# One-hot matrices of a graph's edges: stored by the score stage and loaded by the sum stage

## The chip, the cores and the metric

The kernel runs on one core of one Trainium2 chip. The metric is the device time of one execution in microseconds: the median of three runs of the kernel before is 6316.85 us (6315.42 to 6333.95).

The core has five engines that run side by side and meet at semaphores: TensorE (PE, with its weight loads shown as PEld), VectorE (DVE), ScalarE (ACT), GpSimd (POOL) and SyncE (SP), which here only issues DMAs. A DMA moves data between DRAM and the on-chip SBUF, spread over 16 DMA engines, and adds 16 to its semaphore when it has landed.

## The reference

The program is two layers of graph network and experts over 6250 nodes of 256 features. The change touches the first layer's gating graph, which has 131072 edges:

```python
h = (x_flat @ W_gat).reshape(M, HEADS, NUM_EXPERTS)
e = leaky_relu(a_src[src] + a_dst[dst], 0.2)
ee = exp(e - segment_max(e, dst, M)[dst])
alpha = ee / (segment_sum(ee, dst, M)[dst] + 1e-16)
agg = segment_sum(h[src] * alpha[:, :, None], dst, M)       # the graph sums
scores = layernorm(agg + b_gat) ...                          # choose 2 of 4 experts
out = sum over chosen experts e of g_e * (gelu(x @ W1[e] + b1[e]) @ W2[e] + b2[e])
```

## The kernel before

The edges have been sorted by destination in an earlier stage and cut into chunks of 128 edges, so that all edges of a chunk go to one tile of 128 nodes. For each chunk, `arr["lo"]` holds each edge's destination within the tile (0 to 127, one edge per partition), `arr["src"]` its source, and `arr["tile"]` the tile's number. There are 1088 chunks. The matrix with a row for each edge and a one in the column of its destination, 128 x 128, is the chunk's one-hot. It is a comparison of a row 0..127 with the column of `lo`. Multiplied by it, values per edge are summed per node; multiplied by its transpose, values per node are spread to the edges.

Two stages make it.

`graph_scores_and_experts` (the scores stage, 2402 to 3820 us) takes 272 steps of four chunks, in 17 groups of 16. In each step GpSimd issues four indirect gathers of 128 short rows by source (line 728, in the helper `gather_rows`); VectorE makes the one-hots of the next step into `OL`, one of two halves (line 1065); TensorE turns them (line 1099), ScalarE copies the turned ones to `OLT`, TensorE multiplies them with the tiles' values (line 1125), and VectorE adds (lines 1075 to 1078). In three of four steps TensorE also computes one expert for one tile of nodes (lines 1106 and 1113); VectorE adds its bias (line 1084) and SP stores it to `YE` (line 1002). The order on each engine is written out by hand; every wait is on a count.

After a softmax over the edges, `graph_sums` (the sums stage, 3941 to 4225 us) takes 68 steps of 16 chunks, four buffers deep, in 17 turns of a loop of four steps. VectorE makes sixteen one-hots in bf16 (line 1317, from a bf16 copy of `lo`, line 1304) and the weighted values `full` (line 1318). ScalarE and GpSimd split these f32 values into three bf16 parts, each of the engines waiting for the other: ScalarE rounds (1348), GpSimd subtracts (1371), ScalarE rounds (1354), GpSimd subtracts (1374), ScalarE rounds (1358). TensorE loads sixteen places into registers (line 1386), waits for the one-hots and the last part (1388, 1389) and does sixteen matmuls, each of a one-hot with 73 columns, adding at the chunk's place in PSUM (line 1391). `summed` then frees the buffer, for VectorE and ScalarE four steps on. SP has nothing to do in this stage.

Of the kernel before, what the change touches and what calls it, by code (L numbers as in the profile page):

```python
# [4 lines left out]
P = 128  # L5
# [937 lines left out]

def graph_scores_and_experts(nc, chunks, table, Q, arr, S, feats, own, XT1, YE, w1, w2, bias1, bias2, weights, consts):

# [13 lines left out]
    with ExitStack() as ctx:  # L959
        def sb(n, s, d=f32):  # L960
            return ctx.enter_context(nc.sbuf_tensor(f"es2_{n}", s, d))
# [5 lines left out]
        idx = sb("idx", [P, SLOTS, UNIT], i32)  # L967
        OL = sb("OL", [P, 2, UNIT, P], bf16)
        OLT = sb("OLT", [P, 2, UNIT, P])
# [10 lines left out]
        fetched = [sem(f"fetched{i}") for i in range(GROUP_TILES)]  # L980
        stored = [sem("stored0"), sem("stored1")]
        gathered = pool_dma_signals(nc, "es2", SLOTS)
# [10 lines left out]
        @block.sync  # L993
        def _(sp):
            def fetch(i, tile):
                sp.dma_start(xT[:, i].rearrange("p a c -> p (a c)"), XT1[bass.ds(tile * P, P), :]).then_inc(fetched[i], 16)

            def group(g, units, more):
                for v in range(units):
                    i, e = v // GE, v % GE  # L1000
                    sp.wait_ge(taken, g * UNITS + (v + 3))
                    sp.dma_start(YE[bass.ds((g * GROUP_TILES + i) * P, P), e * D:(e + 1) * D], y[:, v % 2, :]
                                 ).then_inc(stored[v % 2], 16)
                    if e == GE - 1 and i < more:
                        sp.wait_ge(hid, g * UNITS + (v + 1))
                        fetch(i, g * GROUP_TILES + (GROUP_TILES + i))

            for half in range(2):
                sp.sem_inc(stored[half], 16)
            with nc.allow_non_contiguous_dma("short vectors"):  # L1010
                for to, part in weights:
                    sp.dma_start(to, part).then_inc(held, 16)
            for i in range(GROUP_TILES):
                fetch(i, i)
            with sp.Fori(0, groups - 2) as g:
                group(g, UNITS, GROUP_TILES)
            group(groups - 2, UNITS, tail_tiles)
            group(groups - 1, tail_tiles * GE, 0)
            for half in range(2):
                sp.wait_ge(stored[half], 16 + 16 * (TILES + 1) * GE // 2)  # L1020

        @block.scalar
# [40 lines left out]
        def _(dve):  # L1063
            def one_hots(half, at):
                nc.vector.tensor_tensor(OL[:, half], rows(iota[:, :], UNIT), columns(arr["lo"][:, at], P),
                                        ALU.is_equal).then_inc(hot, 1)

            def group(g, units):
                for s in range(GROUP):
                    half, slot = s % 2, s % SLOTS  # L1070
                    at = bass.ds((g * GROUP + s) * UNIT, UNIT)
                    one_hots(1 - half, bass.ds((g * GROUP + (s + 1)) * UNIT, UNIT))
                    dve.wait_ge(queried, g * GROUP + (s + 2))
# [22 lines left out]
        def _(pe):  # L1096
            def turn(half):
                for k in range(UNIT):
                    last = nc.tensor.transpose(OT[half][:, k, :], OL[:, half, k, :], identb[:, :])  # L1099
                last.then_inc(turned, 1)  # L1100
# [16 lines left out]
            def group(g, units, name):  # L1117
                for s in range(GROUP):
# [11 lines left out]
                    pe.wait_ge(hot, g * GROUP + (s + 2))  # L1130
                    turn(1 - half)
                    u = unit_of(s)
# [14 lines left out]
            pe.wait_ge(hot, 1)  # L1147
            turn(0)
            pe.wait_ge(held, 16 * len(weights))
# [110 lines left out]

def graph_sums(nc, chunks, AGG, arr, EX, feats, consts):

# [7 lines left out]
    assert steps * STEP == chunks and steps % DEEP == 0  # L1270
    iotab = consts["iotab"]
    G = GH * GE
# [4 lines left out]
    assert T <= 7 * PER + 1 and PER == 7  # L1277
    places = arr["tile"].shape[1]
    with ExitStack() as ctx:
# [9 lines left out]
        OL = sb("OL", [P, DEEP, STEP, P], bf16)  # L1289
        lob = sb("lob", [P, places], bf16)  # L1290
# [3 lines left out]
        hot, weighted, copied, high, lessened, middle, left, low, summed, cleared, placed, taken = (  # L1294
            sem(n) for n in ("hot", "weighted", "copied", "high", "lessened", "middle", "left", "low", "summed", "cleared",
                             "placed", "taken"))
        block = ctx.enter_context(nc.Block())

        @block.vector
        def _(dve):  # L1300
            V = nc.vector
            V.memset(zero[:], 0.0)
            V.memset(W[:, :, :, 3 * C:wide], 1.0).then_inc(cleared, 1)
            V.tensor_copy(lob[:], arr["lo"][:])
            V.tensor_scalar(bank[:], arr["tile"][:], 37, None, ALU.mult).then_inc(placed, 1)
# [6 lines left out]
            with dve.Fori(0, steps // DEEP) as t:  # L1312
                for s in range(DEEP):
                    at = bass.ds(t * (DEEP * STEP) + s * STEP, STEP)

                    dve.wait_ge(summed, t * DEEP + (s + 1))
                    V.tensor_tensor(OL[:, s], rows(iotab[:, :], STEP), columns(lob[:, at], P), ALU.is_equal).then_inc(hot, 1)
                    V.tensor_tensor(full[:, s, :, 0:G].rearrange("p k (h e) -> p k h e", h=GH),
                                    feats[:, at, :].rearrange("p k (h e) -> p k h e", h=GH),
                                    EX[:, 0:GH, at].rearrange("p h c -> p c h").unsqueeze(3).to_broadcast(  # L1320
                                        [P, STEP, GH, GE]), ALU.mult).then_inc(weighted, 1)
# [55 lines left out]
        def _(pe):  # L1377
# [1663 lines left out]
def build(nc, ins, out):  # L3041
# [6 lines left out]
    TAB = wide("TAB", ROWS, GH * GE + GH)  # L3048
    XT1, YE = wide("XT1", ROWS, D), wide("YE", ROWS, GE * D)
    G = GH * GE  # L3050
    w1 = (CHUNKS1 + P - 1) // P * P
    w2 = (CHUNKS2 + P - 1) // P * P
    with ExitStack() as ctx:
# [23 lines left out]
        if True:  # L3077
            with ExitStack() as inner:
# [4 lines left out]
                with ExitStack() as expert:  # L3083
                    held, items = first_expert_weights(nc, expert, *(i["L0_ffn_" + n] for n in ("W1", "b1", "W2", "b2")))
                    clear(nc, "cs2", [scores[:], feats[:, CHUNKS2:CHUNKS2 + UNIT, :]])
                    graph_scores_and_experts(nc, CHUNKS2, TAB[0:N, :], ADST, arr, S, feats, own, XT1, YE, *held, items, c)
# [3 lines left out]
                graph_sums(nc, CHUNKS2, AGG, arr, scores, feats, c)  # L3090
                gates(nc, AGG, ROW, GATE, i["L0_ffn_b_gat"], i["L0_ffn_ln_gamma"], i["L0_ffn_ln_beta"], c)
# [47 lines left out]
```

## Time and profile before

| | |
|---|---|
| timed runs, median | 6316.85 us |
| profiled execution | 6279.98 us, its span 6278.2 us |
| busy over the span | PE 4614.3 us, POOL 3662.5, DVE 3505.0, ACT 2718.2 |
| scores stage, POOL gathers (L728) | x1088, 1064.5 us |
| sums stage, DVE one-hots (L1317) | x68, 2948 ns each, 200.4 us |
| sums stage, PE matmuls (L1391) | x1088, 138.2 us |

The profile records one execution. A row gives an instruction's line, engine, what it writes and reads, and its length; "idle before" is time in which the engine stood, and the arrow names what ended that. PEq or PEldq is TensorE's sequencer, the part that loads registers and waits for semaphores. PEclk is the granted clock of TensorE as a share of 2.4 GHz. A row of the busy times by window has the window and its length, then busy us and number of instructions of PE, PEld, DVE, ACT and POOL, then PEclk, the DMA engines' busy share and GB/s. A row of the groups by line has xcount | busy us, mean ns of one | idle us before them and what ended it. In the program's names `es_` are tiles of the scores stage, `ev_` of the sums stage, and `fe_w` the experts' weights.

### The profile page before, as it was taken

How to read it: one execution, taken by the hardware profiler on the slowest of the kernel's cores; microseconds unless marked ns; L12 is line 12 of the kernel's file. 1: busy time of each engine (PE TensorE's matmuls, PEld its weight loads, DVE VectorE, ACT ScalarE, POOL GpSimd, SP SyncE). 2: the span in 40 equal slices, each digit the busy share in tenths (PEclk: the TensorE clock that was granted, in tenths of full speed). 3: DMA queues.
4: the chain of work that ended last, by engine and by line, in shares of the span. 5: the costliest groups of instructions: out<-in, count | busy, mean ns of one | idle time of the engine just before them, and what ended most of it. 6: DMA issues, size and time to landing. Idle time of an engine off the chain costs nothing. (4 is left out here: it accounts for less than half of the span.)

```text
span 6278.2 us, 108428 instructions
## 1 busy us (share of the span) xinstructions
PE 4614.3 (73%) x26822; PEld 3663.9 (58%) x26823; DVE 3505.0 (56%) x7488; ACT 2718.2 (43%) x7490; POOL 3662.5 (58%) x3847
## 2 busy tenths in 40 slices
PE   5746666663699966888888883443388999889998
PEld 3434444442344445778887782331177888778787
DVE  7658888856666673222222226998444555555553
ACT  6622111110588732333332330442366666666665
POOL 3357777771577655777777772672455555545551
PEclk8968888876899997888888985555599999999999
DMA  3279999984466533111111111007633333333333
GB/s 115 77 210 310 309 306 305 309 288 96 137 194 196 168 112 77 32 31 32 32 31 32 32 31 10 0 0 249 194 100 102 102 104 103 103 101 102 105 102 73
DMA packets 466134, 787.10 MB, mean 125 GB/s; under 512 B 102040, under 2 KB 329512, under 8 KB 465627
## 3 DMA queue, kind: packets, MB, share of 16 engines
q0 software_dynamic: 155200, 394.25, 23.6%
q1 hardware_dynamic: 303483, 364.04, 18.2%
q10 hardware_dynamic: 7200, 26.22, 1.4%
q14 instruction: 187, 1.53, 0.1%
q8 instruction: 64, 1.05, 0.1%
HBM read 593.77 MB, written 203.28 MB: 127 GB/s over the span
## 5 line engine op out<-in xcount | busy, mean ns | idle before, releaser
L728 POOL DMA_INDIRECT es_got<-TAB,es_idx x1088 | 1064.5, 978 | 370.0 <-issue 315.7
L2684 POOL DMA_INDIRECT sx_got<-XN,sx_idx x833 | 799.4, 960 | 487.7 <-issue 244.7
L842 POOL DMA_INDIRECT es_got<-KV,es_idx x832 | 807.4, 970 | 269.3 <-issue 242.1
L2855 ACT ACTIVATE sx_hT<-sx_HP,se_bias,se_scale 128x128 f32<-128x128 f32 x1568 | 625.9, 452 | 479.4 <-PE sx_HP L2948 454.1
L923 PE MATMUL es_QP<-Q,es_OLT 128*128 x1664 | 552.0, 490 | 173.9 <-ACT es_OLT L882 173.9
L2739 DVE TENSOR_TENSOR sx_AGG<-sx_AGG,sx_SUMS 128x256 f32 x833 | 350.7, 421 | 527.7 <-issue 301.1
L1075 DVE COPY feats<-es_got 128x64 f32 (+1 forms) x272 | 54.6, 201 | 1046.3 <-DMA es_got<-TAB,es_idx 950.4
L1257 PE MATMUL ev_SP<-ev_W,ev_OL 128*128 128x264 f32 x1664 | 524.3, 438 | 54.3 <-DVE AGG L1240 23.7
L923 PEld LDWEIGHTS es_QP<-Q,es_OLT 128*128 128x128 f32 x1664 | 382.4, 241 | 292.3 <-issue 229.7
L2935 PE MATMUL sx_SUMS<-sx_got,sx_OL 128*128 128x256 bf16 x2499 | 373.1, 288 | 221.1 <-DVE sx_AGG L2739 159.6
L1106 PE MATMUL es_HP<-es_xT,fe_w 128*128 128x128 f32 x3200 | 506.9, 325 | 18.8 <-DMA es_xT<-XT 18.8
L1201 POOL TENSOR_TENSOR ev_W<-ev_got,S 128x1024 f32<-128x1024 f32 x208 | 409.0, 1969 | 141.1 <-PE ev_SP L1257 141.0
L1106 PEld LDWEIGHTS es_HP<-es_xT,fe_w 128*128 128x128 f32 x3200 | 478.6, 237 | 19.1 <-DMA fe_bias<-in_L_ffn_b_dram 19.1
L882 ACT ACTIVATE es_OLT<-es_OT 128x512 f32<-128x512 f32 x209 | 124.8, 597 | 839.9 <-PE es_OT L909 834.7
L1240 DVE TENSOR_TENSOR AGG<-AGG,ev_SP 128x264 f32 x832 | 357.1, 429 | 225.2 <-PE ev_SP L1257 168.5
L2935 PEld LDWEIGHTS sx_SUMS<-sx_got,sx_OL 128*128 128x128 bf16 x2499 | 238.0, 103 | 349.9 <-DVE sx_AGG L2739 203.9
L1257 PEld LDWEIGHTS ev_SP<-ev_W,ev_OL 128*128 128x128 f32 x1664 | 251.0, 189 | 327.4 <-DVE AGG L1240 302.9
L1028 ACT ACTIVATE es_OLT<-es_OT 128x512 f32<-128x512 bf16 x273 | 163.0, 597 | 635.2 <-PE es_OT L1099 635.2
L2948 PE MATMUL sx_HP<-sx_xT,se_w 128*128 128x128 f32 x3136 | 434.0, 284 | 1.4 <-ACT sx_hT L2855 0.9
L2948 PE MATMUL sx_HP<-sx_hT,se_w 128*128 128x128 f32 x3136 | 427.4, 281 | 0.0
L2948 PEld LDWEIGHTS sx_HP<-sx_xT,se_w 128*128 128x128 f32 x3136 | 405.2, 200 | 9.3 <-ACT sx_hT L2855 1.2
L3014 PE MATMUL sx_YP<-se_w,sx_hT 128*128 128x256 f32 x1568 | 408.2, 383 | 0.0
(432 smaller groups left out, 9511.6 us busy)
## 6 DMA issues: line engine op xcount, KB each, us to landing
VE<-es_got SPq DMA_DIRECT2D x208, 512.0 KB, 5.4
ev_got<-VE SPq DMA_DIRECT2D x208, 512.0 KB, 4.3
YE<-es_y SPq DMA_DIRECT2D x200, 128.0 KB
cb_y<-YE ACTq DMA_DIRECT2D x50, 512.0 KB, 5.2
es_got<-TAB,es_idx POOLq DMA_INDIRECT x1088, 2.4
sx_got<-XN,sx_idx POOLq DMA_INDIRECT x833, 3.1
es_got<-KV,es_idx POOLq DMA_INDIRECT x832, 4.7
KV<-pj_kv SPq DMA_DIRECT2D x49, 256.0 KB, 2.0
```

The source lines that it names most:

```text
L728: nc.gpsimd.indirect_dma_start(got[:, slot, k, :], None, table, bass.IndirectOffsetOnAxis(ap=idx[:, slot, k:k + 1].bitcast(u32), axis=0)). ...
L842: nc.gpsimd.indirect_dma_start(got[:, slot, k, :], None, table, bass.IndirectOffsetOnAxis(ap=idx[:, slot, k:k + 1].bitcast(u32), axis=0)). ...
L923: last = nc.tensor.matmul(QP[half][:, k, :], OLT[:, half, k, :], Q[:, bass.ds(tiles[k], 1), :].rearrange("p a d -> p (a d)"), start=True, ...
L1106: last = nc.tensor.matmul(HP[half][:, j, :], w1[:, e, c, j * P:(j + 1) * P], xT[:, i, c, :], start=(c == 0), stop=(c == 1), skip_group_che ...
L1201: nc.gpsimd.tensor_tensor(W[:, slot, :, 0:D].rearrange("p k (h d) -> p k h d", h=HEADS), got[:, slot].rearrange("p k (h d) -> p k h d", h= ...
L1240: nc.vector.tensor_tensor(a, a, SP[half][k][:, 0:total], ALU.add).then_inc(added, 1)
L1257: nc.tensor.matmul(SP[half][k][:, 0:total], OL[:, slot, k, :], W[:, slot, k, :], start=True, stop=True, skip_group_check=True).then_inc(su ...
L2684: nc.gpsimd.indirect_dma_start(got[:, j, :], None, table, bass.IndirectOffsetOnAxis(ap=idx[:, parity, j:j + 1].bitcast(u32), axis=0)).then ...
L2855: last = s_.activation(hT[l][:, slot, j, :], HP[l][:, j * P:(j + 1) * P], ACT.Relu, bias=se.bias[l][:, e, j:j + 1], scale=se.scale[l][:, e ...
L2935: last = mm(SUMS[(parity + v) % 2][:, k, :], OL[:, j, :], got[:, j, part * D:(part + 1) * D], start=(part == 0), stop=(part == PARTS - 1), ...
L2948: last = mm(HP[l][:, j * P:(j + 1) * P], se.w[l][:, e, c, j * P:(j + 1) * P], r, start=(c == 0), stop=(c == 1), skip_group_check=True)
L3014: last = mm(YP[v % 2][:, 0:D], hT[layers - 1][:, v % 2, c, :], se.w[2][:, v, c, :], start=(c == 0), stop=(c == 1), skip_group_check=True)
```

## The change

The scores stage keeps its one-hots. `OL` has four slots and not two; SP stores each step's four one-hots (128 rows of 1 KB) to a new DRAM tensor `HOT`, with a semaphore for each slot (`kept`), on which VectorE waits before it writes the slot again. The sums stage no longer makes one-hots, nor the bf16 copy of `lo`: SP loads each step's sixteen (512 KB, four pieces of 1 KB a partition) into the same four buffers, and TensorE waits for `fetched` where it waited for `hot`. Buffers, matmuls and values are the same.

```diff
-        OL = sb("OL", [P, 2, UNIT, P], bf16)
+        OL = sb("OL", [P, SLOTS, UNIT, P], bf16)
...
             def group(g, units, more):
-                for v in range(units):
+                for s in range(GROUP):
+
+                    sp.wait_ge(hot, g * GROUP + (s + 1))
+                    sp.dma_start(HOT[bass.ds((g * GROUP + s) * P, P), :], OL[:, s % SLOTS].rearrange("p k c -> p (k c)")
+                                 ).then_inc(kept[s % SLOTS], 16)
+                    v = unit_of(s)
+                    if v is None or v >= units:
+                        continue
                     i, e = v // GE, v % GE
                     sp.wait_ge(taken, g * UNITS + (v + 3))
...
-                    one_hots(1 - half, bass.ds((g * GROUP + (s + 1)) * UNIT, UNIT))
+                    dve.wait_ge(kept[(s + 1) % SLOTS], g * (GROUP // SLOTS * 16) + ((s + 1) // SLOTS * 16 + 16))
+                    one_hots((s + 1) % SLOTS, bass.ds((g * GROUP + (s + 1)) * UNIT, UNIT))
...
+        @block.sync
+        def _(sp):
+            with sp.Fori(0, steps // DEEP) as t:
+                for s in range(DEEP):
+
+                    sp.wait_ge(summed, t * DEEP + (s + 1))
+                    sp.dma_start(OL[:, s].rearrange("p (a k) c -> p a (k c)", a=PARTS_OF),
+                                 HOT[bass.ds((t * DEEP + s) * (PARTS_OF * P), PARTS_OF * P), :].rearrange("(a p) d -> p a d", p=P)
+                                 ).then_inc(fetched[s], 16)
...
-            V.tensor_copy(lob[:], arr["lo"][:])
...
                     dve.wait_ge(summed, t * DEEP + (s + 1))
-                    V.tensor_tensor(OL[:, s], rows(iotab[:, :], STEP), columns(lob[:, at], P), ALU.is_equal).then_inc(hot, 1)
...
-                    pe.wait_ge(hot, t * DEEP + (s + 1))
+                    pe.wait_ge(fetched[s], t * 16 + 16)
                     pe.wait_ge(low, t * DEEP + (s + 1))
```

On VectorE in the sums stage, the first two steps of the loop stood so before (`ev_OL` are the one-hots, `ev_full` the weighted values):

```order
L1304 CAST ev_lob<-c_lo 128x1160
L1305 TENSOR_SCALAR ev_bank<-c_tile 1x1160
L1307 TENSOR_SCALAR ev_bank<-ev_bank 1x1160
L1309 SCALAR_TENSOR_TENSOR ev_place<-c_tile,ev_bank 1x1160
...
L1317 TENSOR_TENSOR ev_OL<-iotab,ev_lob 128x2048
L1318 ISA
L1318 TENSOR_TENSOR ev_full<-feats,S 128x16x16
L1316 REGISTER_ALU
L1317 ISA
L1317 TENSOR_TENSOR ev_OL<-iotab,ev_lob 128x2048
```

And so they stand now:

```order
L1326 TENSOR_SCALAR ev_bank<-c_tile 1x1160
L1328 TENSOR_SCALAR ev_bank<-ev_bank 1x1160
L1330 SCALAR_TENSOR_TENSOR ev_place<-c_tile,ev_bank 1x1160
...
L1338 TENSOR_TENSOR ev_full<-feats,S 128x16x16
L1337 REGISTER_ALU
L1338 ISA
L1338 TENSOR_TENSOR ev_full<-feats,S 128x16x16
```

The cast and the one-hots are gone; the weighting is what is left on VectorE for each step.

On SP in the scores stage, from the group's first unit, before (`es_y` is an expert's result, `es_xT` the next tile's input):

```order
L1002 DMA YE<-es_y 128x256
L1001 REGISTER_ALU
L1002 ISA
L1002 DMA YE<-es_y 128x256
L1001 REGISTER_ALU
L1002 ISA
L1002 DMA YE<-es_y 128x256
```

And now (`es_OL` are the step's four one-hots):

```order
L1002 DMA HOT<-es_OL 128x512
L1008 ISA
L1009 ISA
L1009 DMA YE<-es_y 128x256
L1001 REGISTER_ALU
L1002 ISA
L1002 DMA HOT<-es_OL 128x512
L1008 REGISTER_ALU
L1009 ISA
L1009 DMA YE<-es_y 128x256
```

A store of one-hots stands ahead of each store of an expert's result, and a fourth one where the step has no expert.

## Rows read from the trace of the kernel before

**Rows 1.** Busy times by window, of the five engines, in five stretches.

```profile
600.00:1000.00 400.00, 264.16 (x1012) 192.21 (x1013) 333.81 (x398) 60.37 (x172) 302.63 (x312) 0.84 0.94 308
2300.00:2340.00 40.00, 26.53 (x156) 19.36 (x154) 32.83 (x144) 15.02 (x36) 21.88 (x61) 1.00 0.39 119
2412.00:2416.00 4.00, 0.00 (x0) 0.00 (x0) 0.00 (x0) 0.00 (x0) 0.94 (x1) 0.50 1.08 322
2600.00:3000.00 400.00, 339.16 (x2318) 319.47 (x2318) 104.93 (x371) 119.30 (x384) 305.22 (x312) 0.86 0.19 32
3960.00:4020.00 60.00, 31.54 (x250) 25.79 (x249) 60.00 (x31) 29.55 (x63) 49.03 (x31) 0.50 0.00 0
```

**Rows 2.** Groups by line, 3930 to 4240 us.

```profile
L1317 DVE TENSOR_TENSOR ev_OL<-iotab,ev_lob 128x2048 bf16<-128x2048 bf16 x68 | 200.4, 2948 | 0.4 <-DVEq L1311 0.4
L1374 POOL TENSOR_TENSOR ev_rest<-ev_rest,ev_W 128x384 f32<-128x384 f32 x68 | 146.7, 2157 | 48.5 <-ACT ev_W L1354 48.5
...
L1371 POOL TENSOR_TENSOR ev_rest<-ev_full,ev_W 128x384 f32<-128x384 f32 x68 | 74.0, 1088 | 135.2 <-ACT ev_W L1348 135.2
```

**Rows 3.** Instructions in order of time, from 4061 us: start, length, engine.

```profile
4061.13 2.98 DVE L1317 TENSOR_TENSOR ev_OL<-iotab,ev_lob 128x2048 bf16<-128x2048 bf16 x1
...
4062.68 2.19 POOL L1374 TENSOR_TENSOR ev_rest<-ev_rest,ev_W 128x384 f32<-128x384 f32 x1 [0.71 <-ACT ev_W L1354]
...
4064.04 1.11 DVE L1318 TENSOR_TENSOR ev_full<-feats,S 128x256 f32 x1
4064.83 1.08 POOL L1371 TENSOR_TENSOR ev_rest<-ev_full,ev_W 128x384 f32<-128x384 f32 x1
...
4065.07 2.98 DVE L1317 TENSOR_TENSOR ev_OL<-iotab,ev_lob 128x2048 bf16<-128x2048 bf16 x1
```

**Rows 4.** The same view at the end of the stage.

```profile
4211.35 2.03 PE L1391 MATMUL ev_SUMS<-ev_W,ev_OL 128*128 128x73 bf16 x16 [1.89 <-ACT ev_W L1358]
...
4212.29 0.90 POOL L1374 TENSOR_TENSOR ev_rest<-ev_rest,ev_W 128x384 f32<-128x384 f32 x1 [0.71 <-ACT ev_W L1354]
...
4213.15 0.89 POOL L1371 TENSOR_TENSOR ev_rest<-ev_full,ev_W 128x384 f32<-128x384 f32 x1
...
4214.72 2.04 PE L1391 MATMUL ev_SUMS<-ev_W,ev_OL 128*128 128x73 bf16 x16 [1.34 <-ACT ev_W L1358]
...
4218.11 2.03 PE L1391 MATMUL ev_SUMS<-ev_W,ev_OL 128*128 128x73 bf16 x16 [1.34 <-issue]
```

**Rows 5.** The same view at the start of the stage.

```profile
3941.64 0.89 DVE L1304 CAST ev_lob<-c_lo 128x1160 bf16<-128x1160 f32 x1
...
3945.78 2.29 DVE L1317 TENSOR_TENSOR ev_OL<-iotab,ev_lob 128x2048 bf16<-128x2048 bf16 x1 [0.43 <-DVEq L1311]
...
3949.07 2.30 POOL L1371 TENSOR_TENSOR ev_rest<-ev_full,ev_W 128x384 f32<-128x384 f32 x1 [135.19 <-ACT ev_W L1348]
...
3952.09 2.52 POOL L1374 TENSOR_TENSOR ev_rest<-ev_rest,ev_W 128x384 f32<-128x384 f32 x1 [0.72 <-ACT ev_W L1354]
...
3955.42 2.01 PE L1391 MATMUL ev_SUMS<-ev_W,ev_OL 128*128 128x73 bf16 x16 [9.83 <-ACT ev_W L1358]
```

**Rows 6.** TensorE's sequencer by line, four short windows: ns, first and last start.

```profile
L1389 PEldq EVENT_SEMAPHORE  x1: 51/51/51, 4203.3 to 4203.3; - x1
...
L1386 PEldq TENSOR_LOAD <-ev_place x1: 1108/1108/1108, 4205.8 to 4205.8; - x1
...
L1389 PEldq EVENT_SEMAPHORE  x1: 51/51/51, 4207.2 to 4207.2; - x1
...
L1386 PEldq TENSOR_LOAD <-ev_place x1: 1106/1106/1106, 4209.3 to 4209.3; - x1
```

**Rows 7.** DMA issues, whole span: KB each, median us from issue to landing.

```profile
ev_got<-VE SPq DMA_DIRECT2D x208, 512.0 KB, 4.3
...
fe_w<-in_L_ffn_W_dram SPq DMA_DIRECT2D x8, 512.0 KB, 6.7
```

**Rows 8.** The page, part 5: the copy that waits for the gathers.

```profile
L1075 DVE COPY feats<-es_got 128x64 f32 (+1 forms) x272 | 54.6, 201 | 1046.3 <-DMA es_got<-TAB,es_idx 950.4
```

More of the change, by code:

```diff
@@ L941, with graph_scores_and_experts @@
 GROUP_TILES = 3
-def graph_scores_and_experts(nc, chunks, table, Q, arr, S, feats, own, XT1, YE, w1, w2, bias1, bias2, weights, consts):
+def graph_scores_and_experts(nc, chunks, table, Q, arr, S, feats, own, XT1, YE, HOT, w1, w2, bias1, bias2, weights, consts):
     steps = chunks // UNIT
@@ L980, in graph_scores_and_experts @@
         fetched = [sem(f"fetched{i}") for i in range(GROUP_TILES)]
-        stored = [sem("stored0"), sem("stored1")]
+        stored, kept = [sem("stored0"), sem("stored1")], [sem(f"kept{i}") for i in range(SLOTS)]
         gathered = pool_dma_signals(nc, "es2", SLOTS)
@@ L1009, in _ @@
                 sp.sem_inc(stored[half], 16)
+            for slot in range(SLOTS):
+                sp.sem_inc(kept[slot], 16)
             with nc.allow_non_contiguous_dma("short vectors"):
@@ L1020, in _ @@
                 sp.wait_ge(stored[half], 16 + 16 * (TILES + 1) * GE // 2)
+            for slot in range(SLOTS):
+                sp.wait_ge(kept[slot], 16 + 16 * (steps // SLOTS))
         @block.scalar
@@ L1063, in _, with one_hots @@
         def _(dve):
-            def one_hots(half, at):
-                nc.vector.tensor_tensor(OL[:, half], rows(iota[:, :], UNIT), columns(arr["lo"][:, at], P),
+            def one_hots(slot, at):
+                nc.vector.tensor_tensor(OL[:, slot], rows(iota[:, :], UNIT), columns(arr["lo"][:, at], P),
                                         ALU.is_equal).then_inc(hot, 1)
@@ L1096, in _, with turn @@
         def _(pe):
-            def turn(half):
+            def turn(half, slot):
                 for k in range(UNIT):
-                    last = nc.tensor.transpose(OT[half][:, k, :], OL[:, half, k, :], identb[:, :])
+                    last = nc.tensor.transpose(OT[half][:, k, :], OL[:, slot, k, :], identb[:, :])
                 last.then_inc(turned, 1)
@@ L1130, in group @@
                     pe.wait_ge(hot, g * GROUP + (s + 2))
-                    turn(1 - half)
+                    turn(1 - half, (s + 1) % SLOTS)
                     u = unit_of(s)
@@ L1147, in _ @@
             pe.wait_ge(hot, 1)
-            turn(0)
+            turn(0, 0)
             pe.wait_ge(held, 16 * len(weights))
@@ L1258, in _, with graph_sums @@
                                          start=True, stop=True, skip_group_check=True).then_inc(summed, 1)
-def graph_sums(nc, chunks, AGG, arr, EX, feats, consts):
+def graph_sums(nc, chunks, HOT, AGG, arr, EX, feats, consts):
     STEP, DEEP = 4 * UNIT, 4
@@ L1270, in graph_sums @@
     assert steps * STEP == chunks and steps % DEEP == 0
-    iotab = consts["iotab"]
     G = GH * GE
@@ L1278, in graph_sums @@
     places = arr["tile"].shape[1]
+    PARTS_OF = STEP // UNIT
     with ExitStack() as ctx:
@@ L1289, in graph_sums @@
         OL = sb("OL", [P, DEEP, STEP, P], bf16)
-        lob = sb("lob", [P, places], bf16)
         bank, place = sb("bank", [1, places], i32), sb("place", [1, places], i32)
@@ L1293, in graph_sums @@
         SUMS = ctx.enter_context(nc.psum_tensor("ev2_SUMS", [P, 8, 512], f32))
-        hot, weighted, copied, high, lessened, middle, left, low, summed, cleared, placed, taken = (
-            sem(n) for n in ("hot", "weighted", "copied", "high", "lessened", "middle", "left", "low", "summed", "cleared",
+        weighted, copied, high, lessened, middle, left, low, summed, cleared, placed, taken = (
+            sem(n) for n in ("weighted", "copied", "high", "lessened", "middle", "left", "low", "summed", "cleared",
                              "placed", "taken"))
+        fetched = [sem(f"fetched{i}") for i in range(DEEP)]
         block = ctx.enter_context(nc.Block())
+        @block.sync
[6 more added lines that the diff above has]
+                                 ).then_inc(fetched[s], 16)
         @block.vector
@@ L3049, in build @@
     XT1, YE = wide("XT1", ROWS, D), wide("YE", ROWS, GE * D)
+    HOT = wide("HOT", CHUNKS2 // UNIT * P, UNIT * P, bf16)
     G = GH * GE
@@ L3085, in build @@
                     clear(nc, "cs2", [scores[:], feats[:, CHUNKS2:CHUNKS2 + UNIT, :]])
-                    graph_scores_and_experts(nc, CHUNKS2, TAB[0:N, :], ADST, arr, S, feats, own, XT1, YE, *held, items, c)
+                    graph_scores_and_experts(nc, CHUNKS2, TAB[0:N, :], ADST, arr, S, feats, own, XT1, YE, HOT, *held, items, c)
                 leaky(nc, S)
@@ L3089, in build @@
                 AGG = inner.enter_context(nc.sbuf_tensor("AGG2", [P, TILES + 1, GRAPH_COLS], f32))
-                graph_sums(nc, CHUNKS2, AGG, arr, scores, feats, c)
+                graph_sums(nc, CHUNKS2, HOT, AGG, arr, scores, feats, c)
                 gates(nc, AGG, ROW, GATE, i["L0_ffn_b_gat"], i["L0_ffn_ln_gamma"], i["L0_ffn_ln_beta"], c)
```

## The prediction

> **What bounds the kernel now.** I looked for the stretch of `graph_sums` in the busy times by window [rows 1]: from 3960 to 4020 us VectorE is busy for 60.00 of 60 us, TensorE for 31.54, the DMA engines not at all. Then the groups by line of the whole stage [rows 2]: 68 steps, in which VectorE's one-hot (L1317, 2948 ns, 200.4 us) is the largest item. GpSimd's two subtractions come next. They have the same shape, 128x384 f32, yet L1371 costs 1088 ns and L1374 costs 2157 ns, which is the thing to explain.
>
> The order of time does so [rows 3]. One step goes 4061.13 to 4065.07, 3.94 us. The one-hot starts at 4061.13 and runs to 4064.1. L1374 starts inside it, at 4062.68, and ends only at 4064.87, 0.76 us after the one-hot ends. L1318 starts at 4064.04, lasts 1.11 us, and ends 0.28 us after L1374. Where VectorE has nothing left to do [rows 4], L1374 takes 0.90 us and L1371 0.89 us; where nothing of GpSimd is under way [rows 5], the one-hot takes 2.29. L1371 then takes until 4065.90, and the next one-hot, started at 4065.07, is again 0.7 us longer than by itself. So the two engines take turns: each instruction of one stands while one of the other runs. The step is the sum of four turns, 2.28 + 0.76 + 0.28 + 0.75 = 4.07, less some 0.1 of overlap, and GpSimd's wait of 0.71 for ScalarE lies beside the one-hot. TensorE waits 1.9 us of each step for that.
>
> What comes next is visible in the last three steps, where no one-hot is left [rows 4]: TensorE's steps start at 4211.35, 4214.72 and 4218.11, so 3.38 us apart, and the last idle, 1.34 us, is put down to issue, not to ScalarE. It is made of 2.03 us for sixteen matmuls at half clock and then a register load of 1.1 us with its surroundings. At a turn of the loop (every fourth step) it is longer [rows 6]: from the end of the wait at 4203.3 to the next register load at 4205.8 are 2.5 us, elsewhere (4207.2 to 4209.3) 2.1. So a loop turn has 0.4 us more: 3.78.
>
> **The scores stage: what is added.** 272 stores of 128 KB, 128 rows of 1 KB; a wait of VectorE ahead of each one-hot on the store that left the same slot four steps before; and a wait of SP on the one-hot, ahead of each store. What is queued behind VectorE's wait is one step's copy, add, copy and expert add, and then TensorE's turn. The store of step s goes out on SP once the YE store of the step before it has gone, that is, about one step after its one-hot; its slot is wanted again three steps later. A step is four gathers, 312 gathers in 400 us [rows 1], so 5.13 us, and the slack is some 10 us against landings of 4.3 to 6.7 us for transfers four times as large [rows 7]. I cost the wait at nothing; if that cover were gone, each microsecond of lateness would cost up to 272 us.
>
> The bound of the stage is GpSimd's gathers: VectorE idles 950.4 us in the 272 steps for their landing [rows 8], but GpSimd has none to wait for. Do 25 GB/s more slow it? The nearest row is the other gather stage [rows 1]: 0.94 of the DMA engines' time and 308 GB/s there, 0.19 and 32 GB/s here, and 312 gathers cost 302.63 and 305.22 us busy in 400 us each. So traffic doesn't slow the issuing. Bounds: below, nothing to gain, since GpSimd's work is unchanged; above, one packet time ahead of each gather's landing wouldn't reach GpSimd at all, and for what I can't see I keep 0.05 us a step, 14 us. I take 0. What VectorE's and SP's longer instruction streams cost lies in their idle time.
>
> **The sums stage: what is removed and moved.** The one-hot goes from VectorE (68 times), and its cast of `lo`, 0.89 us, once. In its place SP loads 512 KB a step, four buffers deep, once `summed` frees one.
> - Steady part. VectorE then has L1318 alone, at most the 1.11 us of [rows 3]. GpSimd's round is 0.89 + 0.71 + 0.90 = 2.50 us [rows 4], up to 2.9 if it stands behind L1318 twice by 0.2. Both are under TensorE's 3.38, and both run ahead by up to four buffers, so what is late next is TensorE itself, and of it the register load. Between its first start, 3955.42 [rows 5], and its last, 4218.11 [rows 4], lie 67 intervals and 262.7 us. New: 51 x 3.38 + 16 x 3.78 = 232.9. Gain 29.8.
> - Start. Ahead of TensorE's first matmul [rows 5] the cast goes (0.7 of its 0.89 shows), the first one-hot that stands ahead of the first L1318 (2.2), and the turns that the first two subtractions lost (2.30 and 2.52 against some 1.0 each: 2.8, of which I take 2.6). Gain 5.5. The first load covers this only just: issued when `summed` is raised, about 3944.9 (the loop's first one-hot, 3945.78, less 0.2 and the cast's 0.7), it lands 4.3 us later by [rows 7], 3949.2, and TensorE would start at 3949.9. At 6.7 us it would be 1.6 us late.
> - The loads. Each is issued when TensorE ends step s-4 and wanted by step s, 1.35 + 3 x 3.48 = 11.8 us later, against 4.3 us for 512 KB in rows of 4 KB and 6.7 us for the experts' weights, 512 KB, of which half are in the same 1 KB pieces [rows 7], with several in flight. Rate: 512 KB in 3.48 us is 151 GB/s; the weights moved at 322 GB/s between 2412 and 2416 [rows 1]. Hidden. What it costs if not is a rival below.
>
> Sum: 0 - 29.8 - 5.5 = -35.3, bounds -28 (no start gain, some of GpSimd's turns left) to -38, and +14 from the scores stage. The profiled execution took 6279.98 us (span 6278.2), which is 36.9 below the median of the timed runs, 6316.85. So 6244.7 on its own terms, and against the median 6281.5; I predict 6281.
>
> A rule speaks to the heart of this. The Trainium skill, "GPSIMD Engine Reference", Specifications, has GpSimd's SBUF interfaces shared with VectorE, with contention for VectorE instructions of two SBUF inputs. L1317 and L1318 both are such, and the rows agree (0.90 against 2.19 us); by a reading in which L1374's 2.19 is its own cost nothing would be gained, the first rival. A rule speaks against the loads: "DMA: Bandwidth & Descriptors", Bandwidth, gives 0.95 us for 64 KB and 6.15 us for 1 MB, by which I estimate 3.4 us for 512 KB, hardly under TensorE's 3.48; the trace's 322 GB/s (1.6 us) is kinder. By the page the sum would stand, but with no margin.
>
> **Rivals.**
> - GpSimd's round is its own bound. L1371 + 0.71 + L1374 is 1.08 + 0.71 + 2.19 = 3.98, the whole step [rows 3], so with the one-hot gone nothing would move in the steady part. For: GpSimd never waits for anything but the 0.71. Against: 0.90 and 0.89 the moment VectorE stops. Time: 6316.85 - 5.5 = 6311. Chance 0.08.
> - The loads bound the stage (the other sign). Place: `fetched` ahead of each sixteen matmuls. It decides from a pitch of 3.93 us, 133 GB/s. If in effect one load were under way at a time, the pitch would be 4.3 and 0.33 to issue, 4.65: 68 x (4.65 - 3.93) = +49, less the start's 5.5: 6360; at 6.7 it would be +190. For: 1 KB pieces landed at 6.7. Against: those were sixteen transfers in a burst at 322 GB/s, and four buffers allow 11.8 us. Chance 0.06.
> - TensorE's clock rises. It is granted 0.50 (1.2 GHz) now with TensorE busy 31.54 of 60 us; in the projecting stage it has 1.00 (2.4 GHz) with 26.53 of 40 [rows 1]. TensorE would be busy 2.03 of 3.48, 58%, in between. For: 66% is near. Against: there the matmuls are f32 ones of 256 columns, here 73 columns of bf16, and in the last steps, closer together, the clock stayed. Price: at most half of 2.03 goes, step 2.47; GpSimd's round at 2.5 to 2.9 then binds, say 2.7: 68 x 0.78 = 53 more, 6228. Chance 0.08.
> - The scores stage slows by 0.05 to 0.15 us a step through the stores: 14 to 41 us, 6295 to 6322. Against: the equal pace of the two gather stages [rows 1]. Chance 0.07.
>
> **How the numbers follow.** My forecast has 0.71, its own range 6268 to 6295. About 0.3%, 19 us, is what a measurement of this kernel tells from no change. Faster than 6298: nearly all of my forecast (0.70), the clock (0.08), a little of the scores rival (0.02): 0.80. Slower than 6336: the loads, and the tail of the timed runs' own spread (they reach 6334): 0.08. The rest, 0.12, is the same. The range takes in GpSimd's rival and most of the scores rival, and part of the way to the clock: 6240 to 6320.
>
> **What would show it.** Right: 68 L1374-like rows near 0.9 to 1.1 us; TensorE's starts 3.38 apart and 3.78 at a loop turn, idle put down to issue; first matmul 8.3 us after the place where the cast started, not 13.8; the stage some 35 us shorter; gathers still 312 in 400 us. Wrong: TensorE waiting for the loads, or starts 3.9 apart with L1374 still over 2 us, or a clock above 0.5 there, or VectorE waiting ahead of the one-hots in the scores stage.

## The result, and the profile after

The changed kernel takes 6274.35 us, the median of 13 runs (6228.88 to 6297.52); the kernel before 6316.85 us, again of 13 (6294.88 to 6343.85). The two medians lie 42.5 us apart. The ratio of the two sets of runs is 0.9925, with a 95% interval of 0.99 to 0.9951, which is 47 us less, between 31 and 63. The forecast was 6281, 35 less. Timed again on another chip the ratio was 0.9937 (0.9904 to 0.9971). The profiled execution took 6241.31 us, its span 6239.5, which is 38.7 below the span before. That difference is a sum of gains and losses in several stages, and only one of them is touched by the change. The runs vary by more than the effect; two traces of each kernel, cut into stages, separate the two:

| stage, and how it is bounded in the trace | before, two traces | after, two traces |
|---|---|---|
| first gather stage, first to last gather of KV | 1086.3, 1097.9 | 1103.1, 1089.4 |
| projecting stage, last load of VE to first copy of features | 255.4, 286.8 | 262.2, 256.5 |
| scores stage, first to last copy of features | 1389.7, 1392.6 | 1396.4, 1395.1 |
| sums stage, first memset to first copy out of PSUM | 278.8, 278.9 | 236.9, 236.9 |
| last large stage, first gather to last activation | 1808.9, 1808.7 | 1788.8, 1792.9 |

The sums stage is 41.9 us shorter, and that number comes again to 0.2 us in every trace. The last stage is 16 to 20 us shorter, which nothing in the forecast foresaw. The scores stage is 2.5 to 7 us longer. The first two lines go both ways.

The busy times by window of the profile after (columns as in [rows 1]): the first gather stage, the scores stage, and 60 us of the sums stage.

```profile
600.00:1000.00 400.00, 269.83 (x997) 196.43 (x996) 328.09 (x392) 59.47 (x168) 300.98 (x310) 0.80 0.94 305
2600.00:3000.00 400.00, 338.26 (x2326) 318.85 (x2327) 105.50 (x368) 120.33 (x387) 305.19 (x312) 0.86 0.27 58
4040.00:4100.00 60.00, 36.30 (x288) 29.98 (x288) 12.89 (x17) 34.12 (x71) 32.16 (x36) 0.50 0.50 157
```

In the sums stage VectorE is busy 12.89 of 60 us where it was busy 60.00 [rows 1], the DMA engines half of the time at 157 GB/s. TensorE is the busiest with 36.30. Its granted clock is still 0.50, the lower of its two levels, 1.2 GHz. In the scores stage the DMA share went from 0.19 to 0.27, and GpSimd still issues 312 gathers in 400 us, with 305.19 us busy against 305.22.

The groups by line of the sums stage after, to be held against [rows 2]:

```profile
L1411 PE MATMUL ev_SUMS<-ev_W,ev_OL 128*128 128x73 bf16 x1088 | 137.1, 240 | 95.6 <-issue 87.6 <-ACT ev_W L1378 8.0
...
L1394 POOL TENSOR_TENSOR ev_rest<-ev_rest,ev_W 128x384 f32<-128x384 f32 x68 | 62.2, 914 | 48.4 <-ACT ev_W L1374 48.4
L1391 POOL TENSOR_TENSOR ev_rest<-ev_full,ev_W 128x384 f32<-128x384 f32 x68 | 61.3, 902 | 188.0 <-ACT ev_W L1368 188.0
L1338 DVE TENSOR_TENSOR ev_full<-feats,S 128x256 f32 x68 | 50.5, 746 | 170.8 <-PE ev_SUMS L1411 170.3 <-DVEq L1332 0.5
```

The second subtraction (L1394, L1374 before) takes 914 ns where it took 2157, with not a character of it changed; the first 902 for 1088. VectorE now idles 170.3 us for TensorE, which has to free a buffer first. TensorE's idle is 87.6 us of "issue" and 8.0 for ScalarE.

The same stage in order of time, one step and the next loop turn (columns as in [rows 3]):

```profile
4074.12 2.02 PE L1411 MATMUL ev_SUMS<-ev_W,ev_OL 128*128 128x73 bf16 x16 [1.27 <-issue]
...
4075.91 0.90 POOL L1394 TENSOR_TENSOR ev_rest<-ev_rest,ev_W 128x384 f32<-128x384 f32 x1 [0.71 <-ACT ev_W L1374]
...
4076.32 0.76 DVE L1338 TENSOR_TENSOR ev_full<-feats,S 128x256 f32 x1 [2.67 <-PE ev_SUMS L1411]
...
4077.38 2.01 PE L1411 MATMUL ev_SUMS<-ev_W,ev_OL 128*128 128x73 bf16 x16 [1.24 <-issue]
...
4077.73 0.90 POOL L1391 TENSOR_TENSOR ev_rest<-ev_full,ev_W 128x384 f32<-128x384 f32 x1 [0.93 <-ACT ev_W L1368]
...
4081.09 2.04 PE L1411 MATMUL ev_SUMS<-ev_W,ev_OL 128*128 128x73 bf16 x16 [1.70 <-issue]
```

TensorE's sixteen matmuls start at 4074.12 and 4077.38, 3.26 us apart, with an idle of 1.24 us ahead that waits for nobody; at the turn of the loop 3.71, with 1.70 idle. L1394 takes 0.90 with VectorE's weighting just behind it, and the weighting takes 0.76 us, where the shortest of its 68 took 0.42: it starts at 4076.32, half a microsecond before the subtraction ends, and still has to let it finish.

The start of the stage, against [rows 5], and its end, against [rows 4]:

```profile
3964.53 0.87 DVE L1326 TENSOR_SCALAR ev_bank<-c_tile 1x1160 int32<-1x1160 int32 x1
...
3967.67 0.42 ACT L1364 ACTIVATE ev_full<-S 128x128 f32<-128x128 f32 x1 [3.96 <-DVEq L1332]
...
3969.15 1.10 POOL L1391 TENSOR_TENSOR ev_rest<-ev_full,ev_W 128x384 f32<-128x384 f32 x1 [136.56 <-ACT ev_W L1368]
...
3970.97 0.90 POOL L1394 TENSOR_TENSOR ev_rest<-ev_rest,ev_W 128x384 f32<-128x384 f32 x1 [0.72 <-ACT ev_W L1374]
...
3972.56 2.03 PE L1411 MATMUL ev_SUMS<-ev_W,ev_OL 128*128 128x73 bf16 x16 [4.09 <-ACT ev_W L1378]
```

```profile
4195.92 2.01 PE L1411 MATMUL ev_SUMS<-ev_W,ev_OL 128*128 128x73 bf16 x16 [1.24 <-issue]
...
4199.21 1.98 PE L1411 MATMUL ev_SUMS<-ev_W,ev_OL 128*128 128x73 bf16 x16 [1.28 <-issue]
```

The cast stood at the place of L1326, 3964.53. From there to the first matmul, 3972.56, it is 8.0 us, where it was 13.8. The two first subtractions are 1.10 and 0.90 us and not 2.30 and 2.52. From the first start to the last, 4199.21, it is 226.7 us against 262.7.

What the new transfers take from issue to landing, part 6 of the page, and the copy of features of part 5:

```profile
HOT<-es_OL SPq DMA_DIRECT2D x272, 128.0 KB, 2.1
ev_OL<-HOT SPq DMA_DIRECT2D x68, 512.0 KB, 3.5
```

```profile
L1087 DVE COPY feats<-es_got 128x64 f32 (+1 forms) x272 | 54.8, 201 | 1048.1 <-DMA es_got<-TAB,es_idx 964.5
```

A store of one-hots lands in 2.1 us and a load of sixteen in 3.5 us, where the forecast took 4.3 to 6.7 from transfers of before [rows 7]. VectorE waits 964.5 us for the gathers, against 950.4 [rows 8], and in the whole scores stage no idle time of VectorE is put down to a store.

### The profile page after: what moved, and what is told of

Read it like the earlier page. It is cut to its first block and busy times, and to the rows that moved or that the text cites. A ratio compares the mean times of both kernels' runs of the same rounds, so it can differ in the third digit from the quotient of the medians.

```text
span 6239.5 us, 109631 instructions
## 1 busy us (share of the span) xinstructions
PE 4614.6 (74%) x26821; PEld 3669.1 (59%) x26823; DVE 3289.6 (53%) x7419; ACT 2722.0 (44%) x7490; POOL 3579.5 (57%) x3847
## 5 line engine op out<-in xcount | busy, mean ns | idle before, releaser
L1087 DVE COPY feats<-es_got 128x64 f32 (+1 forms) x272 | 54.8, 201 | 1048.1 <-DMA es_got<-TAB,es_idx 964.5
```

## The experiments

**Where the gain lies: stores alone, loads alone, both.** The first has the scores stage of the changed kernel and the sums stage of before; the second the other way round, loading zeros that a few stores wrote at the scores stage's start.

```diff
 stores alone, in graph_sums (as before the change)
...
+                    V.tensor_tensor(OL[:, s], rows(iotab[:, :], STEP), columns(lob[:, at], P), ALU.is_equal).then_inc(hot, 1)
...
-                    pe.wait_ge(fetched[s], t * 16 + 16)
+                    pe.wait_ge(hot, t * DEEP + (s + 1))
 loads alone, in graph_sums (and no stores of one-hots)
-                                 HOT[bass.ds((t * DEEP + s) * (PARTS_OF * P), PARTS_OF * P), :]...
+                                 HOT[s * (PARTS_OF * P):(s + 1) * (PARTS_OF * P), :]...
```

> The scores stage stores its one-hots as in the changed kernel, the sums stage makes its own as before; what is stored is read by nobody. My theory (the stores are hidden: GpSimd's gathers set the pace): the time of before within 0.3%, the scores stage from its first to its last copy of features 1390 us as before, sums stage from first memset to first copy out 279 us. Rival (the stores slow the scores stage): that stage is 1397 us or more, as in the one profile of after, and the whole is slower by 7 us or more.

> The scores stage is that of before (plus sixteen stores of zeros at its start, in an idle time); the sums stage loads its one-hots, but always the same zeros, so the sums are left out. My theory (all of the gain is in the sums stage): 42 us faster than before (0.9934), sums stage 237 us, scores stage 1390 us. Rival (part of the 42 us measured between the medians comes from elsewhere, such as the scores stage's third and fourth slot): less than 30 us faster.

> The changed kernel once more, beside the others on one chip. My theory: 0.9925 to 0.994 of before, sums stage 237 us, scores stage between 1390 and 1397 us. If the stores cost something it is slower than the kernel that only loads by 7 us or more; if they don't, the two are within 0.2%.

Stores alone: 0.9954 of before (0.9924 to 0.9983); sums stage 279.0, scores stage 1400.6, last stage 1784.9. Loads alone: 0.9894 (0.9853 to 0.9934); 236.7, 1394.5 and 1789.3. The changed kernel: 0.9937; 236.9, 1395.1 and 1792.9. So the whole of the sums stage's 42 us follows the loads. But both theories of the first run missed something: a kernel that only does more work than before came out faster than before, by 0.0046 where 0.003 was allowed. Its sums stage is that of before. Its scores stage, 1400.6, lies where the rival had it (1397 or more), so the gain has to be in the last stage. The loads alone gained more than their 42 us for the same reason: the ratio makes it 67 us. That is followed up below.

The third expectation had a test for the cost of the stores: the changed kernel slower than loads alone by 7 us or more. By the medians it is, 6279.60 against 6243.27, and yet that shows no cost. The runs of one kernel differ in TensorE's mean granted clock, and the time goes with it. Of the changed kernel's twelve runs seven had 0.826 or less and took 6274.19 to 6293.45, five had 0.835 or more and took 6229.97 to 6233.46. Of the six with loads alone only one had 0.823, 6283.42; the four at 0.832 to 0.837 took 6230.52 to 6245.41. At like clocks the changed kernel isn't the slower one.

What do the stores cost the scores stage itself? It took 1395.1 to 1400.6 us with stores and 1394.5 without, in the traces of that chip; on the next chip 1393.5 to 1397.2 with (three kernels) and 1394.5 without. The differences, -1 to +6 us, are as large as those between executions of one program (1396.4 and 1395.1 after, 1389.7 and 1392.6 before). Some microseconds at most, not told from none.

**Whether the two engines take turns.** The kernel before, with half of the subtractions left out:

```diff
-nc.gpsimd.tensor_tensor(rest[:, s], full[:, s], W[:, s, :, 0:C], ALU.subtract)
+nc.gpsimd.tensor_tensor(rest[:, s, 0:STEP // 2], full[:, s, 0:STEP // 2], W[:, s, 0:STEP // 2, 0:C], ALU.subtract)
... and the second subtraction likewise
```

> The kernel before, with GpSimd's two subtractions of the sums stage over half the columns (128x192), so the second halves of the lower parts are left out; VectorE's work is the same. My theory (VectorE and GpSimd take turns, the step is the sum of the turns 2.28 + 0.76 + 0.28 + 0.75): the two subtractions shrink by some 0.4 us each, the one-hot on VectorE gets shorter than 2.98 us with nothing changed on VectorE, and the step falls from 3.94 to the 3.3 to 3.4 us of TensorE, the stage from 279 to some 237 us. Rival (VectorE is full by itself, 2.98 + 1.11 being its own lengths): steps stay 3.94 apart and the one-hot at 2.98 us.

Its sums stage in order of time:

```profile
4070.20 2.29 DVE L1318 TENSOR_TENSOR ev_OL<-iotab,ev_lob 128x2048 bf16<-128x2048 bf16 x1 [0.78 <-PE ev_SUMS L1392]
...
4070.53 2.36 POOL L1375 TENSOR_TENSOR ev_rest<-ev_rest,ev_W 128x192 f32<-128x192 f32 x1 [0.71 <-ACT ev_W L1355]
...
4071.40 2.03 PE L1392 MATMUL ev_SUMS<-ev_W,ev_OL 128*128 128x73 bf16 x16 [1.35 <-issue]
4072.40 0.77 DVE L1319 TENSOR_TENSOR ev_full<-feats,S 128x256 f32 x1
...
4074.80 2.04 PE L1392 MATMUL ev_SUMS<-ev_W,ev_OL 128*128 128x73 bf16 x16 [1.37 <-issue]
```

L1318 is the one-hot, untouched: 2.29 us, where in the kernel before it takes 2.98 [rows 3]. Here the first subtraction (L1372) has ended before the one-hot starts; in the kernel before it ran into it. The rival had 2.98 and steps of 3.94; the steps are 3.40. So 0.7 us of VectorE's 2.98 were GpSimd's. And the other way: L1375 has half the elements, and still takes 2.36 us, since it starts at 4070.53 under the one-hot and stands until that ends at 4072.49; 0.40 us after that it is done. The stage took 250.1 us and not the 237 of my expectation, which forgot that the first one-hot still stands ahead of the first matmul (14.9 us from the memset, not 8.3) and that loop turns are longer. The steps came out as expected.

**The changed kernel with the one-hots back on VectorE, into tiles that nobody multiplies.**

```diff
...
+                    V.tensor_tensor(SPARE[:, s], rows(iotab[:, :], STEP), columns(lob[:, at], P), ALU.is_equal).then_inc(hot, 1)
...
+                    pe.wait_ge(hot, t * DEEP + (s + 1))
```

> The changed kernel, with the one-hots loaded and also made on VectorE into spare tiles that nobody multiplies; TensorE waits for both. My theory: steps back to 3.94 us, the second subtraction back to 2.19 us, the stage at 279 us as before, so that the whole gain is from taking the one-hot off VectorE and the loads cost nothing. Rival (the loads themselves cost something, hidden in the changed kernel): steps longer than 3.98.

```profile
L1343 DVE TENSOR_TENSOR ev_SPARE<-iotab,ev_lob 128x2048 bf16<-128x2048 bf16 x68 | 200.4, 2947 | 0.4 <-DVEq L1337 0.4
L1400 POOL TENSOR_TENSOR ev_rest<-ev_rest,ev_W 128x384 f32<-128x384 f32 x68 | 146.7, 2157 | 48.5 <-ACT ev_W L1380 48.5
...
L1344 DVE TENSOR_TENSOR ev_full<-feats,S 128x256 f32 x68 | 74.9, 1102 | 0.0
L1397 POOL TENSOR_TENSOR ev_rest<-ev_full,ev_W 128x384 f32<-128x384 f32 x68 | 74.0, 1088 | 139.9 <-ACT ev_W L1374 139.9
```

These groups of its sums stage are those of [rows 2] to a nanosecond or so: 2947 and 2157 ns, with the loads running beside them at 131 GB/s. The stage is 278.8 us. The loads cost the stage nothing that shows, and taking the one-hot off VectorE is the whole gain of the stage.

**What binds after: TensorE's sequencer.** First the loop written out, so that no step has a loop turn; then the sixteen places loaded once ahead of the loop.

```diff
 the loop written out
-            with pe.Fori(0, steps // DEEP) as t:
+            for t in range(steps // DEEP):
 places loaded once
+            regs = [pe.alloc_register(f"ev2_place{k}") for k in range(STEP)]
+            pe.load(regs, place[0:1, 0:STEP])
-                    pe.load(regs, place[0:1, bass.ds(t * (DEEP * STEP) + s * STEP, STEP)])
...
```

> The changed kernel with TensorE's loop of the sums stage written out (17 times 4 steps), so that there is no loop turn. My theory (TensorE's sequencer sets the pace of the sums stage): its steps are 3.25 us apart throughout, 16 times 0.45 us go, the stage takes 230 us and not 237, the whole some 7 us less than the changed kernel. Rival (something else paces the stage, such as the loads or GpSimd's round, and the loop turn is only where it shows): the stage stays at 237 us.

> The changed kernel, with the sixteen places loaded into TensorE's registers once ahead of the loop and not each step (so every step adds at the same places, and the sums are left out). My theory (TensorE's step is 2.03 of matmuls and 1.24 around the register load): steps fall from 3.25 to GpSimd's round of 2.5 to 2.7 us, the idle ahead of TensorE is then put down to ScalarE, and the stage falls from 237 to about 185 us. Rival (GpSimd's round or the loads are as slow as TensorE): steps stay above 3.1 us.

TensorE's matmuls with the loop written out:

```profile
4101.55 2.10 PE L1411 MATMUL ev_SUMS<-ev_W,ev_OL 128*128 128x73 bf16 x16 [1.14 <-issue]
4104.80 2.04 PE L1411 MATMUL ev_SUMS<-ev_W,ev_OL 128*128 128x73 bf16 x16 [1.14 <-issue]
4108.00 2.00 PE L1411 MATMUL ev_SUMS<-ev_W,ev_OL 128*128 128x73 bf16 x16 [1.17 <-issue]
```

These starts are 3.25 and 3.20 us apart, the idle 1.14 to 1.17; over the whole stage the steps are 3.16 to 3.40, 3.23 in the mean, and none stands out. The stage takes 226.6 us, 10.3 less than after, where 7 were expected. In the sequencer's rows two instructions of 51 and 32 ns, which work out an address and a count, are gone from three steps in four too, and one of 51 ns has come (EVENT_SEMAPHORE), so some 0.03 us less in each of 51 steps, 1.6 us in all; what is left is open. The whole takes 6244.54 us, 0.988 of before (0.984 to 0.9919), and is the fastest kernel of this study that leaves nothing out.

TensorE's matmuls with the places loaded once:

```profile
4116.46 1.17 PE L1411 MATMUL ev_SUMS<-ev_W,ev_OL 128*128 128x73 bf16 x16 [1.48 <-ACT ev_W L1378]
4119.17 2.04 PE L1411 MATMUL ev_SUMS<-ev_W,ev_OL 128*128 128x73 bf16 x16 [1.55 <-ACT ev_W L1378]
4121.74 1.17 PE L1411 MATMUL ev_SUMS<-ev_W,ev_OL 128*128 128x73 bf16 x16 [0.52 <-ACT ev_W L1378]
4124.21 1.17 PE L1411 MATMUL ev_SUMS<-ev_W,ev_OL 128*128 128x73 bf16 x16 [1.30 <-ACT ev_W L1378]
```

The starts are 2.5 to 2.7 us apart and the idle waits for ScalarE (L1378), the end of GpSimd's round, as expected; the stage takes 183.3 us (185 expected). The lengths hold a surprise: sixteen matmuls take 1.17 us in three steps of four and 2.04 in the fourth, all at a granted clock of 0.50. TensorE's sequencer has at this line, after and with the places loaded once (columns as in [rows 6]):

```profile
L1411 PEldq FUSED_REGOPS  x1088: 37/37/37, 3972.5 to 4200.9; - x182
```

```profile
L1411 PEldq FUSED_REGOPS  x272: 37/37/37, 4025.6 to 4193.7; - x136
```

After, it has one instruction of 37 ns for each of the 1088 matmuls. With the places loaded once it has one for 272 of them: sixteen in the step of 2.04 us (4119.17) and none in the two steps of 1.17 beside it. So of the 2.03 us that I had read as matmuls at half clock, 0.87 go with working out an address for each: 127 ns a matmul against 73.

**How far the loads are from their limit.** Each load issued twice:

```diff
+                    sp.dma_start(AGAIN[:, s]..., HOT[...]).then_inc(fetched[s], 16)
...
-                    pe.wait_ge(fetched[s], t * 16 + 16)
+                    pe.wait_ge(fetched[s], t * 32 + 32)
```

> The changed kernel with each load of one-hots issued twice, the second into spare tiles, TensorE waiting for both: 1 MB a step, 314 GB/s at the pace of 3.34 us. My theory (a load lands long before it is wanted and has half of the bandwidth free): between 3.3 and 3.6 us a step, stage 237 to 250 us. Rival (the loads are near their limit at 157 GB/s): steps of 5 us or more, stage above 350 us.

The busy times of 60 us of its sums stage:

```profile
4069.00:4129.00 60.00, 35.22 (x281) 29.16 (x281) 14.02 (x18) 34.05 (x71) 32.47 (x36) 0.50 0.97 311
```

311 GB/s with the DMA engines 0.97 busy, and the stage takes 238.4 us, 1.5 more than with half the bytes. The loads had a factor of about two to spare; the edge is near here, as twice the bytes left TensorE 9.1 us of idle time in the whole stage that a DMA ended.

**The last stage.** Four kernels ask why it is shorter. The first is the kernel before with no edit; the next two are the kernel before with one line more each; the last is stores alone with each store replaced by an increment of its semaphore.

```diff
 before, with the tensor declared
+    HOT = wide("HOT", CHUNKS2 // UNIT * P, UNIT * P, bf16)
 before, with four more semaphores
+        kept = [sem(f"kept{i}") for i in range(SLOTS)]
 waits without stores
-                    sp.dma_start(HOT[...], OL[...]).then_inc(kept[s % SLOTS], 16)
+                    sp.sem_inc(kept[s % SLOTS], 16)
```

> The kernel before, for a second trace of it. In the first one the last large stage (second experts and neighbours, from its first gather to its last activation) takes 1808.9 us, in the six traces with the new tensor 1781 to 1793, though nothing of the change lies there. Theory A (it is a property of the program): 1800 to 1812 us again, the KV gather stage and the projecting stage varying as before. Theory B (it varies from execution to execution): under 1795.

> The kernel before, with the 35.7 MB tensor HOT declared in DRAM and never used. Theory A1 (where the tensors lie in DRAM sets the pace of the last stage): that stage takes 1781 to 1793 us and not 1809, and the timed runs are some 15 to 20 us below the kernel before at the same granted clock. Theory A2 (the instruction streams' length or place does it, or the extra semaphores): it stays at 1803 to 1809 us and the timed runs are the same as before.

> The kernel before with four more semaphores in the scores stage, cleared by GpSimd at its end and otherwise unused. Theory B1 (the number of semaphores or GpSimd's four more instructions shift something): the last stage takes 1781 to 1793 us. Theory B2 (it is the longer streams of VectorE and SP, or the stores): it stays at 1803 to 1809 us.

> The kernel that only stores, with SP raising the slot's semaphore itself in place of each store: VectorE's and SP's waits are there, no byte is moved. Theory B2a (the instruction streams): the last stage takes 1781 to 1793 us as with the stores, and the scores stage 1390 to 1394 us. Theory B2b (the 35.7 MB written): it takes 1803 to 1809 us.

| kernel | last stage, us | scores stage |
|---|---|---|
| before, first and second trace | 1808.9, 1808.7 | 1389.7, 1392.6 |
| before with half subtractions | 1802.8 | 1394.5 |
| before with the tensor declared | 1802.9 | 1390.7 |
| before with four more semaphores | 1802.3 | 1380.7 |
| VectorE's and SP's waits, no stores | 1781.3 | 1381.3 |
| stores alone | 1784.9 | 1400.6 |
| loads alone | 1789.3 | 1394.5 |
| after, two traces | 1788.8, 1792.9 | 1396.4, 1395.1 |
| after, loop written out, places once | 1791.1, 1787.4 | 1395.6, 1397.2 |
| after, loads twice, spare one-hots | 1789.4, 1781.2 | 1393.5, 1396.5 |

Two traces of one program agree to 4 us where the programs differ by 16 to 28, so it belongs to the program and not to the execution. The tensor in DRAM alone doesn't do it: 1802.9, and timed it is 1.0018 of before (0.9987 to 1.0048), so theory A1 falls. Nor do the semaphores (B1 falls). The waits without a byte moved do it in full, 1781.3, so it isn't the traffic (B2b falls). Nor is it TensorE's clock: over the last stage 0.94 is granted with the four semaphores and with the waits, 21 us apart. TensorE's work is nearly the same too (busy 1569.1 and 1565.1 us of the stage); what is shorter is mostly its idle time. What the short ones share is that VectorE's and SP's instruction streams differ from before ahead of the last stage, and that the tensor is declared; how that makes a later stage 1% faster I can't say, nor why the three variants of before lie 6 us under it. No run moved one engine's stream alone, or without the tensor. The cause stays open. The last kernel also shows, against its neighbour of the same chip, that VectorE's and SP's waits cost the scores stage nothing: 1381.3 and 1380.7 (both below the 1390 to 1394 that were expected, so the waits are not the reason for that).

## Why the prediction was right, and where its steps missed

- **The mechanism, turns of two engines: right**, and shown from both sides by the halved subtractions and the spare one-hots. GpSimd's round as its own bound (chance 0.08) is out: 2157 ns became 914.
- **TensorE is next: right.** Starts even apart, idle put down to issue for 87.6 of 95.6 us, and both edits of its sequencer's work moved the stage. Two readings were off. TensorE didn't wait 1.9 us of each step for the turns: 1.34 of it is its own issue [rows 4], and only some 0.6 was to be gained. And its 2.03 us are not all matmuls; 0.87 of it is the sequencer's addresses.
- **The steady part: mis-sized.** 29.8 us forecast, 36.0 measured (262.7 less 226.7). The term that failed is the step: 3.38 and at a loop turn 3.78 forecast, 3.27 and 3.73 in the mean after. I read it from the last steps of before, and for TensorE's stream of before it holds: with half subtractions, where that stream is unchanged, the 67 steps took 233.1 us (3984.24 to 4217.38), against 232.9 forecast. What I missed is that the change takes something from this stream. The sequencer of before has an instruction for its second wait in each of the 68 steps (L1389, EVENT_SEMAPHORE, 51 ns), the trace after has none, and the kernel with the spare one-hots has it again. That is some half of the 0.11; the rest is open.
- **The start: right**, 5.5 forecast and 5.8 measured. The first load was the worry there; at 3.5 us to landing it was in time.
- **The scores stage at 0: within what can be told** (-1 to +7 us between traces; the rival's 14 to 41 us is out). No idle time is put down to `kept`, and the gathers kept their pace.
- **The loads: right**, hidden with a factor of two. The rival of the other sign priced loads one at a time; they overlap. From the Trainium skill, "DMA: Bandwidth & Descriptors", Bandwidth, which gives 0.95 us for 64 KB and 6.15 us for 1 MB, I had estimated 3.4 us for 512 KB. One load took 3.5 us from issue to landing here, so the estimate is near for a load by itself. My mistake was to hold it against the pitch as if the next load had to wait for it: in the doubled run 1 MB moved in each 3.4 us, 512 KB in 1.7.
- **TensorE's clock: it stayed at 0.50**, with TensorE busy 36.3 of 60 us. The rival's price isn't supported either. I let half of the 2.03 us go at twice the clock, but the places loaded once showed that 0.87 of it is work of the sequencer; what twice the clock would have left of this step, no run shows.
- **Missed entirely: the last stage's 16 to 20 us.** By the traces, 42 us go in the sums stage and 16 to 20 in the last one, and 2.5 to 7 come in the scores stage, some 55 in all. That is also what timed runs of like granted clock show on one chip: 6287.5 us before and 6232.4 after in the mean of the runs at 0.831 and more, 55 less, and 6332.3 and 6286.8 at 0.824 and less, 46 less. The forecast of 35 had the sums stage 6.6 us too small and nothing for the last stage. That it lay within 8 us of the 42.5 between the medians is in part luck, as these two errors were met by how many runs of each kernel fell at which clock.

## What to carry to other kernels

When an instruction on GpSimd takes twice as long as its twin of the same shape, look at what VectorE has under way: the cost of an instruction on one may be the idle time of the other, and taking it away pays twice. Ask for the next bound at the stage's last steps, where the old one has run out, but count which waits still stand there. In a stage that moved nothing while some 300 GB/s were to be had, a matrix that is computed twice was cheaper stored and loaded; here four buffers let the load go out three steps ahead, and fewer were not tried.

## What the runs showed of the hardware that I had not expected

**Whole instructions exclude each other.** A subtraction of half the size that started 1.96 us before the end of a one-hot ended 0.40 us after it, and took 2.36; a whole one that started 1.43 us before the end [rows 3] ended 0.76 after it, and took 2.19. Neither engine slows the other in proportion, one stands. The Trainium skill's "GPSIMD Engine Reference", Specifications, has the SBUF interfaces shared, with contention where VectorE's instruction has two SBUF inputs; the traces agree (0.90 us alone, 2.19 beside the one-hot).

**A stage's clock differs from one execution to the next.** The projecting stage, 60 us of it in three traces (stores alone, after, after again; columns as in [rows 1]):

```profile
2240.00:2300.00 60.00, 52.91 (x171) 37.02 (x170) 35.78 (x156) 17.80 (x39) 24.75 (x69) 0.50 0.29 88
```

```profile
2240.00:2300.00 60.00, 44.85 (x217) 32.27 (x215) 44.65 (x194) 20.61 (x48) 29.91 (x82) 0.83 0.36 108
```

```profile
2240.00:2300.00 60.00, 40.32 (x234) 29.43 (x234) 49.06 (x215) 22.11 (x53) 32.99 (x90) 1.00 0.40 122
```

The program of this stage is the same in all three, and in two of them the kernel is the same. TensorE's granted clock is 0.50, 0.83 and 1.00 there; the stage took 310.7, 262.2 and 256.5 us. At the lower level it is busy 52.91 of 60 us and stays there. The stage's range of 54 us is about that of the timed runs of one kernel, some 60 us, and those go with the clock: of 23 runs of before on one chip the ten with a mean granted clock of 0.831 and more lie at 6287.5 us in the mean, the eleven at 0.824 and less at 6332.3. That this stage makes most of it is argued and not shown, as the timed runs have no stages. The forecast's argument that this stage "has 1.00" was read from one execution only.

**Working out an address for each matmul cost TensorE 54 ns a matmul**: 127 ns against 73, with sixteen small matmuls at the lower clock. In both the address stood in a register; what differs is the sequencer's instruction of 37 ns ahead of each. Loading sixteen places into registers takes 1.1 us, in which no matmul is issued.
